# Perceiver block, feed-forward: VectorE rounds one tile ahead, ScalarE does the GELUs before the next distance, and the scalings of the next rows are spread over other tiles

**Profiler page.** The page is one execution under the profiler, slowest core; times in us unless marked ns, Lnnn a source line. Parts: engine busy times, 40 slices in busy tenths (PEclk is TensorE's granted clock), DMA queues, the critical chain, the costliest instruction groups (busy, mean ns, idle before and its releaser), DMA issues. The chain is left out here.

```text
span 1582.2 us, 30367 instructions
## 1 busy us (share of the span) xinstructions
PE 1561.0 (99%) x11066; PEld 1370.7 (87%) x11066; DVE 1242.2 (79%) x2410; ACT 1033.8 (65%) x2037; POOL 816.1 (52%) x784
## 2 busy tenths in 40 slices
PE   9999999999999999999999999999999999999997
PEld 7889899898999989999899888989988778788886
DVE  6558878787888878888788686767777888888888
ACT  3457777777777768777788532545445777767675
POOL 3318657476583856746456232233434555555654
PEclk9999999999999999999999999999999999999999
DMA  8984636456364554635433584422436721202110
GB/s 253 270 261 150 178 112 184 131 162 183 110 189 124 174 167 126 180 115 156 132 115 100 179 280 147 134 82 94 137 99 210 253 71 54 77 30 74 34 54 27
DMA packets 212051, 221.88 MB, mean 140 GB/s; under 512 B 84736, under 2 KB 156736, under 8 KB 211904
## 3 DMA queue, kind: packets, MB, share of 16 engines
q1 hardware_dynamic: 211904, 219.95, 45.5%
HBM read 158.02 MB, written 61.87 MB: 139 GB/s over the span
## 5 line engine op out<-in xcount | busy, mean ns | idle before, releaser
L79 PE MATMUL p_bank_score<-p_ctxt,p_qo 128*128 128x256 f32 x2304 | 304.5, 286 | 1.0 <-ACT p_probs L1117 0.6
L79 PEld LDWEIGHTS p_bank_score<-p_ctxt,p_qo 128*128 128x128 f32 x2304 | 288.1, 191 | 6.1 <-issue 2.4
L79 PE MATMUL p_bank_mix<-p_probt,p_ctx 128*128 128x512 f32 x1152 | 292.0, 397 | 0.5
L79 PEld LDWEIGHTS p_bank_mix<-p_probt,p_ctx 128*128 128x128 f32 x1152 | 207.4, 189 | 41.8 <-issue 3.8
L1321 DVE SCALAR_TENSOR_TENSOR p_qo<-p_bank_mix,p_odd,p_qo 128x512 fp32r<-128x512 f32 x192 | 143.8, 749 | 57.8 <-ACT p_qo L1131 50.2
L1131 ACT ACTIVATE p_qo<-p_bank_mix,p_odd 128x512 fp32r<-128x512 f32 x192 | 132.4, 690 | 68.4 <-PE p_bank_mix L79 67.8
L1117 ACT ACTIVATE p_probs<-p_bank_score,p_small 128x257 f32<-128x257 f32 x256 | 121.5, 476 | 58.7 <-DVE p_small L1302 54.2
L806 POOL TENSOR_SCALAR p_probs<-p_probs,p_small 128x256 f32<-128x256 f32 x256 | 121.9, 484 | 69.6 <-DVE p_small L1308 69.4
L800 POOL TENSOR_TENSOR p_ctx<-p_ctx_in,p_ctx 128x768 fp32r<-128x768 f32 x64 | 118.4, 1850 | 67.7 <-ACT p_ctx L1106 67.3
L795 POOL TENSOR_TENSOR p_ctx_in<-p_ctx_in,p_odd_in 128x768 f32<-128x768 f32 x64 | 118.2, 1847 | 40.3 <-DMA p_odd_in<-in_ctx_dram 40.3
L1302 DVE TENSOR_REDUCE p_small<-p_bank_score 128x1 f32<-128x257 f32 x256 | 105.6, 416 | 10.3 <-PE p_bank_score L79 7.6
(11 more groups left out here) (305 smaller groups left out, 3910.0 us busy)
## 6 DMA issues: line engine op xcount, KB each, us to landing
p_blocks_in<-in_ctx_dram SPq DMA_DIRECT2D x256, 96.0 KB, 2.4
p_ctx_in<-in_ctx_dram SPq DMA_DIRECT2D x64, 384.0 KB, 3.1
q<-p_ctx SPq DMA_DIRECT2D x64, 256.0 KB, 3.6
ffn<-p_w_raw SPq DMA_DIRECT2D x64, 256.0 KB, 2.9
p_odd_in<-in_ctx_dram SPq DMA_DIRECT2D x64, 192.0 KB, 3.6
p_x<-in_x_dram SPq DMA_DIRECT2D x32, 256.0 KB, 4.1
p_quad<-q SPq DMA_DIRECT2D x32, 256.0 KB, 3.7
p_probt<-q SPq DMA_DIRECT2D x32, 256.0 KB, 3.9
```

Source lines behind the costliest of these rows:

```text
L79: made = e.matmul(out, lhsT, rhs, start=n == 0, stop=n == last)
```

**Old kernel.**

| | before |
|---|---|
| median of 3 runs | 1584.21 us |
| the profiled execution | 1584.16 us, span 1582.2 us |
| granted TensorE clock, mean | 0.999 |
| PE busy (matmul) | 1561.0 us, 99% |
| PEld busy (weight load) | 1370.7 us, 87% |
| DVE busy | 1242.2 us, 79% |
| ACT busy | 1033.8 us, 65% |
| POOL busy | 816.1 us, 52% |

**Computes.**

```python
def float2fix(x, bits):                      # MANT_BITS = 8
    s = 2.0 ** bits
    return round(x * s) / s
def pwlin_gelu_basic(x):                     # 33 breakpoints, step 0.25, on [-4, 4]
    xq = float2fix(x, 8)
    y = interp(xq, _PWL_X, _PWL_Y)           # _PWL_Y: exact GELU at the breakpoints
    y = where(xq > 4, xq, where(xq < -4, 0, y))
    return float2fix(y, 8)
# x: 64 x 32 rows of 512; w1: 512 x 2048; w2: 2048 x 512
h = float2fix(layernorm(x) @ w1 + b1, 8)
h = float2fix(pwlin_gelu_basic(h), 8)
x = x + float2fix(h @ w2 + b2, 8)
```

**Patch.** In the loop over the tiles VectorE now does `snap(n)` first and then `round_up(n + 1)`, where it did `round_up(n)` at the top and `snap(n)` behind the turning; the low half `low_h(n - 2)` follows the rounding, and `join(n - 1)` stands ahead of the low half of the turned rows. ScalarE does `high_h(n - 2)`, `ends(n)` and `distance(n + 1)`, where it did `distance(n)`, scaling and high half of the rows, `ends(n)` and `high_h(n - 1)`. The rows of the next group are loaded in tiles 4, 5, 7, 9 of a group (before 4, 6, 8, 10), scaled in 5, 6, 8, 10 (before 5, 7, 9, 11) and turned in 7, 9, 11, 13 as before. The start and the end of the loop are fitted to it.

```diff
--- before.py
+++ after.py
@@ -1647,12 +1647,12 @@
         def first_weights(s, k, f):
             return after.w1[:, s, k, f * P:(f + 1) * P] if f < KT else wattn[:, s, k, (f - KT) * P:(f - KT + 1) * P]
 
-        def tile_at(n, first):
+        FINISHED = 5
+        LOADED, SCALED, TURNED = (4, 5, 7, 9), (5, 6, 8, 10), (7, 9, 11, 13)
+
+        def tile_at(n, rounds):
             g, f = divmod(n, KF)
-            return [(g + 1) * NRF + (f - first) // 2] if n < NF and g + 1 < NG and f >= first and (
-                f - first) % 2 == 0 and (f - first) // 2 < NRF else []
-
-        LOADED, FINISHED, SCALED, TURNED = 4, 5, 5, 7
+            return [(g + 1) * NRF + rounds.index(f)] if n < NF and g + 1 < NG and f in rounds else []
 
 
         def done_at(n):
@@ -1818,7 +1818,7 @@
             for i in range(3):
                 e.wait_ge(y_out[i], DMA * len(range(i, NT, 3)))
             at = 0
-            for n in range(LOADED, NF + LAG):
+            for n in range(LOADED[0], NF + LAG):
                 for done in done_at(n):
                     for i in range(NRF):
                         load_x(at)
@@ -2144,6 +2144,7 @@
             high_mix(NT - 1)
             ends(1)
             high_h(0)
+            distance(2)
             for n in range(2, NF - 2):
                 g = n // KF
                 if n == FINISHED - 1:
@@ -2151,7 +2152,10 @@
                 for done in done_at(n):
                     for i in range(2):
                         rounded_sum(done * NRF + i)
-                distance(n)
+                if n > 2:
+                    high_h(n - 2)
+                ends(n)
+                distance(n + 1)
                 for i in tile_at(n, SCALED):
                     scale_ordered(i)
                 for i in tile_at(n, TURNED):
@@ -2161,9 +2165,7 @@
                 for done in done_at(n):
                     for i in range(2, NRF):
                         rounded_sum(done * NRF + i)
-                ends(n)
-                high_h(n - 1)
-            distance(NF - 2)
+            high_h(NF - 4)
             ends(NF - 2)
             distance(NF - 1)
             high_h(NF - 3)
@@ -2341,8 +2343,9 @@
             low_h(0)
             for n in range(2, NF - 2):
                 g = n // KF
-                if n >= LAG:
-                    round_up(n)
+                snap(n)
+                if n + 1 >= LAG:
+                    round_up(n + 1)
                 if n >= 3:
                     low_h(n - 2)
                 if n == 3:
@@ -2364,17 +2367,15 @@
                 for i in tile_at(n, TURNED):
                     e.wait_ge(n_blocks[i % 2], NB * DMA * (i // 2 + 1))
                     after.norm.turn_blocks(e, i, ordered=True)
-                snap(n)
+                join(n - 1)
                 for i in tile_at(n, TURNED):
                     after.norm.low(e, i, zts_next[(g + 1) % 2], i % NRF * P)
-                join(n - 1)
                 for done in done_at(n + 1):
                     for i in range(NRF):
                         down_sum(done * NRF + i)
-            round_up(NF - 2)
-            low_h(NF - 4)
             snap(NF - 2)
             round_up(NF - 1)
+            low_h(NF - 4)
             join(NF - 3)
             step(NF - 1)
             low_h(NF - 3)
```

**After the run.** Change in run time: +1.3%.

The changed kernel takes 1604.82 us (median of 4 runs, 1604.64 to 1605.35); the kernel before, run beside it, takes 1584.11 us. The ratio is 1.0131, with a 95% interval of 1.0116 to 1.0146: slower by 20.7 us, where 1578.0 was forecast.

A forecast was written before the change was run, and what follows sets the result against it. TensorE was taken to set the pace where the change acts, at 5.44 us a tile. Three groups losing 2.2 us each make 6.6 us, of which 6.2 were counted as gain: 1578.0 us, between 1575.8 and 1582.4.

The forecast's parts named there:

- TensorE should take 5.44 us a tile and 87.0 us a group: Feed-forward: TensorE sets the pace, twelve matmuls up and twelve down per undisturbed tile, 5.44 us; sixteen tiles 87.0 us.
- The old order loses 2.2 us a group in the turned tiles: Groups stand 89.27 us apart, losing 2.2 us where next rows are scaled and turned: 11.68 us a pair against 10.88.
- a round trip to ScalarE: Vector and scalar loop: VectorE rounds, ScalarE takes the distance, VectorE waits; 0.4 us a tile, 0.8 us a pair.
- Rounding a tile ahead takes away VectorE's wait of 22.4 us for ScalarE: Before 56 steps VectorE waits 22.4 us for the distance; rounding ahead has it ready at the top of the turn.
- Taking 0.8 us off the 11.68 us of a turned pair brings the loop level with TensorE: Turned pair falls to at most 10.9 us against TensorE's 10.88; nearly the whole 6.6 us of three groups should go.
- The last group gives nothing: Last group of rows: it turns nothing and its end is ordered nearly as before, so no gain comes from there.
- It would end slower if the early rounding delayed the low half, at about 1588.7 us: Rounding waits for TensorE's up block, delaying low halves 0.5 us in nine pairs; slower by over 0.2%, chance 0.07.
- Putting the scalings in other tiles helps: Turned tiles: ScalarE's scalings, 1.295 us each ahead of its GELUs, go mostly to other tiles, so GELUs come little earlier.

**Why the prediction was wrong.**

1578.0 us was forecast, 6.2 us faster; the kernel took 1604.82 us, 20.7 us slower. The main cause: VectorE's joins were moved into the time of GpSimd's products, and the two engines shut each other out. Both join instructions read two operands from SBUF, as GpSimd's products do. In the new order a join starts 0.04 us behind a product and takes 1.79 and 1.54 us instead of 0.68 and 0.69; on average the first rose from 0.684 to 1.52 us and the second from 0.93 to 1.43. With GpSimd's products cut to 8 of 512 columns the changed kernel took 1571.95 us and the kernel before 1572.01 us: the whole difference between the orders hangs on the products. It is not a wait for their results: from 1240 us on no VectorE instruction of the changed kernel waited for GpSimd by a semaphore. With the join alone put back directly behind the snapping, and all else as changed, the kernel took 1584.58 us. The Trainium skill, "SBUF — State Buffer", section "Who interferes with whom", says that a VectorE instruction with two SBUF inputs contends with a GpSimd instruction that reads SBUF, and that the contention is an exclusive lock, in which the order of issue decides who is blocked. The trace agrees to within some 0.1 us: GpSimd's product, begun at 1506.02, ended at 1507.30 us, and the join instruction begun at 1506.06, which takes 0.68 us by itself, ended at 1507.85, 0.55 us behind it.

Point by point:

- *TensorE should take 5.44 us a tile and 87.0 us a group.* Right. With GpSimd's products cut to 8 columns the sums of two groups stood 87.1 us apart (1314.4 and 1401.5), and TensorE waited for nothing.
- *The old order loses 2.2 us a group in the turned tiles.* Right as read, 89.27 against 87.0 us. The loss was put down to a round trip to ScalarE alone. But in every turned pair of the old kernel one join instruction stood beside a product and took 1.67 to 1.79 us instead of 0.69 (one of them from 1284.69 to 1286.46 us, its product begun at 1284.63). That is about 1 us, more than the 0.8 us by which a pair was too slow. And cutting the products in the old order gave back 12.0 us with the round trip still in place (the step then waited 35.7 us for ScalarE). Without the products' hold on VectorE the old loop keeps up; whether it would without the round trip but with the products was not tried.
- *Rounding a tile ahead takes away VectorE's wait of 22.4 us for ScalarE.* Right for the order as changed, where that wait is gone. It saved nothing, and with the join put back, which brings back the old order of a plain tile, 19.0 us of it returned and the kernel was still 20.2 us faster than with the wait gone.
- *Taking 0.8 us off the 11.68 us of a turned pair brings the loop level with TensorE.* This is the step that failed. It took the lengths of the VectorE instructions as fixed, so that a wait removed is time won. They are not: in a tile 0.4 us of wait and some 0.45 us in the step (the first instruction of the snapping) and the low half were exchanged for about 1.3 us more in the join (0.684 to 1.52 and 0.93 to 1.43 us on average). A turned pair took 11.54 us after the change (1371.59 to 1383.13), hardly less, and a plain tile went from 4.93 us, at which the old loop caught up with TensorE after the turned tiles, to 5.48, at which it never does. The outputs of a group, four instructions, rose from 0.92 to 1.72 us each. A group went from 89.3 to 95.1 us.
- *The last group gives nothing.* Wrong: nothing is turned there, but the stretch from the last sums in the loop to the end lost 5.9 us, as every plain tile is slower, 5.48 instead of 4.93 us in a stretch where the vector and scalar loop still had to catch up with TensorE.
- *It would end slower if the early rounding delayed the low half, at about 1588.7 us.* The low halves did come late, and TensorE's waits for them from 1240 us to the end grew from 7.2 to 16.1 us. But the rounding was not the reason: it stood right ahead of the low half in the old order too, and with the products cut to 8 columns it kept its new place, waited 71.3 us for TensorE, and the kernel took only 1571.95 us. The price named, 4.5 us, was about a fifth of the real one.
- *Putting the scalings in other tiles helps.* Without effect: with them back in their old tiles the changed kernel took 1605.2 us.

ScalarE's new order has no part in the loss that could be seen: it stayed in the kernel with the join put back, which took 1584.58 us against 1584.02 for the kernel before, a ratio whose interval holds 1. By itself it was not tried. GpSimd started 1.81 us behind the step before and 2.14 us after in the tiles looked at, so it did not bring the products nearer.

**What to carry to other kernels.**

The length of a VectorE instruction is not fixed while GpSimd works in SBUF beside it. Before its instructions are put in another order, write down for each one what it reads from SBUF and what from PSUM, how long it takes with GpSimd idle and with GpSimd at work, and when GpSimd is active. Here the PSUM reader (the rounding) belonged into GpSimd's time and the join, with two operands from SBUF, out of it. And look for the catching up: where TensorE needs 5.44 us a tile, a loop that runs at 4.93 us after a slow stretch has a reserve, and one that runs at 5.48 us has none.

**What the runs showed of the hardware that was not expected.**

- The exclusion is nearly whole and costs the later one its wait: 0.68 us of work took 1.79 us beside a product of 1.28 us. GpSimd pays as well when it comes second: its first product took 1.71 us in the old order, begun 0.15 us behind a join instruction, and 1.28 us when it came first.
- It also holds for the step, which has one SBUF input, f16 to bf16: 0.28 us alone, 0.61 us when a GpSimd product was still under way (begun at 1401.59 us in the kernel with the join put back, product from 1400.62 to 1402.05). The rounding from PSUM took 0.74 to 0.75 us in every run.
- The products cost even the kernel before 12.0 us of 1584, though GpSimd is busy for only 52% of the span and VectorE never waited for it by a semaphore from 1240 us to the end. No row of waits shows this: it stands only in the mean length of the instructions.
